# One batch to a step in the scatters, gathers and additions of a two-layer gated attention kernel, with ranking moved to the next frame and the second layer held back by eight slots

### What is the reference?

```python
def _L0_ffn_ref(x, Wg, bg, W1, b1, W2, b2):
    gate_logits = xt @ Wg + bg
    topk_vals, topk_idx = jax.lax.top_k(gate_logits, TOP_K)      # 2 of 8
    topk_w = jax.nn.softmax(topk_vals, axis=-1)
    cw = jnp.zeros_like(gate_logits).at[jnp.arange(T)[:, None], topk_idx].add(topk_w)
    h = jax.nn.relu(jnp.einsum('td,edf->tef', xt, W1) + b1)
    y = jnp.einsum('tef,efd->ted', h, W2) + b2
    out = jnp.einsum('te,ted->td', cw, y)
...
x = x + jnp.tanh(g_xattn[0]) * _L0_xattn_ref(_layernorm(x, axis=-1), ctx_1024, ctx_1024, ...)
x = x + jnp.tanh(g_ffn[0]) * _L0_ffn_ref(_layernorm(x, axis=-1), ...)
x = x + jnp.tanh(g_xattn[1]) * _L1_xattn_ref(_layernorm(x, axis=-1), ctx_1024, ...)   # top 32 of 375 scores
x = x + jnp.tanh(g_ffn[1]) * _L1_ffn_ref(_layernorm(x, axis=-1), ...)                 # best 4 of 16 small experts
```

### Which lines change?

Scatters (PUT), gathers (GET) and additions (ADD) go one batch to a step instead of in three parts of one or two batches. The steps of a return, which were three of gathers and then three of additions, become a run in which the addition of a batch comes in the program right behind the gathers of the batch two on. Three steps of rest behind a dispatch stand where six stood. The ranking of a batch moves from slot 13 of its frame to slot 2 of the next, and a group's dispatch waits for that slot. The attention products (PV0, PV1) wait for the copy of their own last tile, where they waited for the latest one. The second layer is held until the first is past slot 8 of frame 12 instead of slot 0, and the allowance by which TensorE's running sum may lead before no more expert units are taken is 45 instead of 30.

```diff
-PUTS = 3
-REST_B, REST_R, REST_A = 1, 6, 0
+REST_B, REST_R = 1, 3
...
+RANKED, NORMED = 2, 8
 PLAN = (
-    {0: ("Q1",), 1: ("K1",), 2: ("XB",), ... 12: ("GATE2", "Q0"), 13: ("RANK", "BO", "BOX")},
+    {0: ("Q1",), RANKED: ("RANK",), 1: ("K1",), 3: ("XB",), ... 12: ("GATE2", "Q0"), 13: ("BO", "BOX")},
...
-BIAS, BIAS0, FORGET = 30, 30, 300
-HOLD = 12, 0
+BIAS, BIAS0, FORGET = 45, 30, 300
+HOLD = 12, 8
...
-        return not self.slots or self.slots[0] > (FIRST[self.g + 1], SLOTS - 1)
+        return not self.slots or self.slots[0] > (FIRST[self.g + 1] + 1, RANKED)
...
-            self.waiting = [("BASE0", self.g)] + [None] * REST_B + [("BASE", self.g)] + [("PUT", (self.g, i)) for i in range(PUTS)] \
+            self.waiting = [("BASE0", self.g)] + [None] * REST_B + [("BASE", self.g)] + [("PUT", (self.g, i)) for i in range(SIZES[self.g])] \
                 + [("ROWS", self.g)] + [None] * REST_R
...
-            self.waiting = [("GET", (self.g, i)) for i in range(PUTS)] + [None] * REST_A \
-                + [("ADD", (self.g, i)) for i in range(PUTS)]
+            size = SIZES[self.g]
+            self.waiting = [(stage, (self.g, i - ago)) for i in range(size + 2) for stage, ago in (("GET", 0), ("ADD", 2))
+                            if 0 <= i - ago < size]
...
-            def weighted(layer, c, m, k):
+            def weighted(layer, c, m, k, last):
...
-                tk, n = t_turns.at[layer]
+                tk, n = t_turns.at[layer, last]
                 pe.wait_ge(t_copied[tk], n)
...
+                    last = arg * SLOTS + 6 if stage == "PV0" else arg * SLOTS - 1
+                    weighted(layer, int(stage[2]), m, k, last)
...
-                    for b in part_of(g, part):
+                    for b in (FIRST[g] + part,):
                         for at in (b * TOP, b * TOP + 1):
                             pool.indirect_dma_start(mix[at - FIRST[g] * TOP], None, io["tile_out"],
                                                     bass.IndirectOffsetOnAxis(ap=row_of[:, at:at + 1], axis=0))\
...
-                    mine = part_of(g, part)
+                    mine = [FIRST[g] + part]
                     dve.wait_ge(mix_landed[part], due(mix_landed[part], 16 * len(mine) * TOP))
```

More of the change, by code:

```diff
@@ L71 @@
 EARLY = {5: ("PV1",), 12: ("PV0",)}
+RANKED, NORMED = 2, 8
 PLAN = (
[2 rows of a table removed]
+    {0: ("Q1",), RANKED: ("RANK",), 1: ("K1",), 3: ("XB",), 4: ("LN1Q",), 5: ("LN2Q",), 6: ("O", "V01"), 7: ("LN1F", "V2", "XQ"),
[1 row of a table added]
     {0: ("Q1", "HWT0"), 1: ("HWT1", "K1"), 2: ("XB", "VAL"), 6: ("O", "V01"), 7: ("LN1F", "V2"), 8: ("LN2F",),
@@ L121, in has @@
             return n == -1
+        if stage == "RANK":
+            return n >= 2
         if stage in PREP:
@@ L137, in todo @@
                     if self.has(layer, stage):
-                        out.append((layer, stage, n))
+                        out.append((layer, stage, n - 1 if stage == "RANK" else n))
         if not early:
@@ L160, in expert_units @@
         yield [("D", t)]
-def part_of(g, part):
-    first = [FIRST[g] + SIZES[g] * i // PUTS for i in range(PUTS + 1)]
-    return range(first[part], first[part + 1])
 def slots_of(layer):
@@ L174, in slots_of @@
             yield n, slot
-    for n in range(BATCH, BATCH + (1, 2)[layer]):
-        for slot in range(SLOTS if n == BATCH else 3):
+    for n in range(BATCH, BATCH + 2):
+        for slot in range(SLOTS if n == BATCH else (RANKED + 1, 3)[layer]):
             yield n, slot
@@ L232, in due_now @@
 def due_now(back, n, slot):
-    if n + 1 >= BATCH or slot < 8 and n >= 0:
+    if n + 1 >= BATCH or slot < NORMED and n >= 0:
         return True
@@ L486, in build @@
         y_stored = [sem(f"y_stored{k}") for k in both]
-        mix_landed = [sem(f"mix_landed{i}") for i in range(PUTS)]
+        mix_landed = [sem(f"mix_landed{i}") for i in range(GROUP)]
         mix_added = sem("mix_added")
@@ L651, in transposes @@
                 mm.then_inc(t_filled[k], 1)
-                t_turns.at[layer] = k, before + 1
-            def weighted(layer, c, m, k):
+                t_turns.at[layer, g] = k, before + 1
+            def weighted(layer, c, m, k, last):
                 if c == 0:
                     wait_turn(pe, (layer, "V2"), m_evacuated, turns)
-                tk, n = t_turns.at[layer]
+                tk, n = t_turns.at[layer, last]
                 pe.wait_ge(t_copied[tk], n)
@@ L686, in run @@
                 if stage in ("PV0", "PV1"):
-                    weighted(layer, int(stage[2]), m, k)
+                    last = arg * SLOTS + 6 if stage == "PV0" else arg * SLOTS - 1
+                    weighted(layer, int(stage[2]), m, k, last)
                 if stage in ("K0", "K1"):
@@ L1256, in run @@
                         dve.drain()
-                    if part == PUTS - 1:
+                    if part == SIZES[g] - 1:
                         dve.drain().then_inc(mix_added, 1)
```

### Where does the old version spend its time?

The page is one execution under the profiler, slowest core; times in us unless marked ns, Lnnn a source line. Parts: engine busy times, 40 slices in busy tenths (PEclk is TensorE's granted clock), DMA queues, the critical chain, the costliest instruction groups (busy, mean ns, idle before and its releaser), DMA issues.

```text
span 1850.3 us, 30740 instructions
## 1 busy us (share of the span) xinstructions
PE 1437.3 (78%) x9750; PEld 1048.4 (57%) x9750; DVE 1206.0 (65%) x3809; ACT 881.2 (48%) x2662; POOL 902.0 (49%) x1320
## 2 busy tenths in 40 slices
PE   5888869997788678898889467765899876657665
PEld 3656558885554446676666345533677664434443
DVE  2333321002435975578889588999876899999994
ACT  4676734443675435545545254532545443334431
POOL 4666651224664664444445555545444455444442
PEclk9898979998888769999999788876999996877687
DMA  6000047872000303453342100004265410000000
GB/s 208 10 18 10 18 148 267 274 263 93 20 15 9 120 30 120 137 195 117 128 153 68 50 1 12 3 9 134 86 225 182 152 61 6 12 11 3 9 3 5
DMA packets 56932, 156.61 MB, mean 85 GB/s; under 512 B 14946, under 2 KB 36052, under 8 KB 43604
## 3 DMA queue, kind: packets, MB, share of 16 engines
q1 hardware_dynamic: 53700, 147.30, 24.0%
q0 software_dynamic: 3072, 7.34, 1.3%
HBM read 140.20 MB, written 14.42 MB: 84 GB/s over the span
## 4 chain that ended last, share of the span: by engine, by line
PE 33%; DVE 31%; POOL 13%; issue 10%; ACT 7%; POOLq 4%; DVEq 2%; DMA 1%; ACTq 0%
DVE rest L1132 14%; PE mb L785 10%; PE mb L792 8%; DVE tops L1140 8%; POOL etile L977 6%; PE sc L640 5%; POOL rden L984 3%; PE tb L649 2%; DVE tops L1113 2%; POOLq L985 2%; PE mb L766 2%; PE mb L693 2%; DVE tops L1114 2%; POOL w L1045 1%; PE mb L746 1%
## 5 line engine op out<-in xcount | busy, mean ns | idle before, releaser
L994 POOL TENSOR_TENSOR etile<-etile,rest 128x375 f32<-128x375 f32 x224 | 215.1, 982 | 347.4 <-DVE rest L1132 346.5
L977 POOL TENSOR_TENSOR etile<-etile,rden 128x375 f32<-128x375 f32 x448 | 356.0, 816 | 40.4 <-issue 11.8
L1132 DVE MATCH_REPLACE8 rest<-tops,rest 128x375 f32<-128x375 f32 x672 | 354.6, 532 | 0.8 <-issue 0.8
L649 PE MATMUL tb<-ident,etile 128*125 128x128 f32 x1344 | 271.3, 325 | 99.0 <-POOL etile L977 95.8
L649 PEld LDWEIGHTS tb<-ident,etile 128*125 128x125 f32 x1344 | 212.1, 215 | 222.3 <-issue 202.2
L1140 DVE MAX8 tops<-rest 128x8 f32<-128x375 f32 x672 | 332.8, 536 | 0.0
L849 ACT ACTIVATE pT<-tb 125x384 f32<-125x384 f32 x448 | 217.0, 500 | 187.5 <-PE tb L649 185.9
L1110 DVE TENSOR_REDUCE top<-sc 128x2 f32<-128x750 f32 x112 | 104.5, 934 | 256.5 <-PE sc L640 256.1
L785 PE MATMUL mb<-xT,w 128*128 128x128 f32 x1600 | 197.1, 283 | 18.9 <-DVE X L1185 10.7
L785 PEld LDWEIGHTS mb<-xT,w 128*128 128x128 f32 x1600 | 193.0, 199 | 25.2 <-DVE X L1185 11.9
L829 ACT ACTIVATE etile<-sc,negm 128x375 f32<-128x375 f32 x224 | 128.8, 575 | 158.1 <-POOL negm L972 158.0
(11 more groups left out here) (173 smaller groups left out, 2100.0 us busy)
## 6 DMA issues: line engine op xcount, KB each, us to landing
w<-in_w SPq DMA_DIRECT2D x100, 1024.0 KB, 5.0
ctxT<-in_ctxT SPq DMA_DIRECT2D x32, 375.0 KB, 3.0
b<-in_b SPq DMA_DIRECT2D x50, 128.0 KB, 4.3
xrow<-tile_rows SPq DMA_DIRECT2D x50, 128.0 KB, 4.4
tile_out<-yrow SPq DMA_DIRECT2D x50, 128.0 KB, 5.0
tile_rows<-w SPq DMA_DIRECT2D x3, 768.0 KB, 13.4
out_x<-out_row SPq DMA_DIRECT2D x16, 112.0 KB, 1.9
X<-in_x SPq DMA_DIRECT2D x1, 1680.0 KB, 10.5
```

What stands on the lines that cost most here:

```text
L649: mm = pe.transpose(tb[k][0:KCH, t * P:(t + 1) * P], etile[layer][g % RING][:, t * KCH:(t + 1) * KCH], ident[:])
L977: pool.tensor_tensor(e[:], e[:], rden[layer][:, s:s + 1].broadcast_to([P, KEYS]), ALU.mult)\
L994: pool.tensor_tensor(e[:], e[:], rest[(g + i) % RESTS][:], ALU.subtract)
L1132: ins = dve.match_replace(z[:], top[:, 8 * r:8 * r + 8], z[:] if r else e[:], 0.0)
```

### How fast was the old version?

| | before |
|---|---|
| median of 3 runs | 1849.94 us (1848.25 to 1855.5) |
| the profiled execution, its time | 1852.09 us |
| its span | 1850.3 us |
| TensorE matmul busy | 1437.3 us (78%) |
| TensorE weight load busy | 1048.4 us (57%) |
| VectorE busy | 1206.0 us (65%) |
| ScalarE busy | 881.2 us (48%) |
| GpSimd busy | 902.0 us (49%) |
| mean granted TensorE clock | 0.863 of full speed |
| moved by DMA | 156.61 MB |

### What happened to the run time?

The edit saved 1.5% of the run time.

The changed kernel takes 1822.32 us (median of 4 runs, 1821.19 to 1826.76) against 1849.1 us: a ratio of 0.985, 95% interval 0.9817 to 0.9883, or 27 us less. In a later call it took 1825.12 us against 1850.28 us, a ratio of 0.9867 (0.9844 to 0.9891). The forecast was 1832 us, so the direction held and the gain was half as large again as the 18 us forecast.

The account below looks back on a forecast made before the run. From about 580 us VectorE was taken to set the pace, TensorE binding only where expert tiles are dense. The terms summed as 1850 - 13 - 9 - 5 + 8 = 1831 us; the forecast was 1832 us, range 1807 to 1854 us.

Parts of the forecast that it names:

- VectorE's idle time is what can be won: From about 580 us to the end VectorE sets the pace, so the change can win time in which it stands still.
- the hole at the second group's return: Around 1030 to 1050 us: some 20 us lost while GpSimd issues gathers four to a step; 13 us expected back.
- the split gives 9 us elsewhere: One batch per step at the dip at 650 us, the third return and the first: 3 us each, 9 in all.
- ranks and product waits are worth 5 us together: Ranking a frame later and attention products waiting for their own copy, the latter where TensorE binds: a gain of 5 us.
- the later start costs 8 us net: Second layer starts 18 us later; about 7 us and part of the rest come back, leaving 8 us net loss.
- The strongest way to the other side: Whole 18 us delay lost, half the second return's hole stays, TensorE binds 5 us more: about 1860 us; slower given 0.15.

### Why was the prediction right in direction and short in size?

The measured gain is 27 us of 1849 (ratio 0.985, interval 0.9817 to 0.9883). VectorE's busy time hardly moved (1206.0 and 1207.9 us); the main cause is that it stands idle for 27 us less. No single part makes it. Three parts of like size do, each read by undoing it in the changed kernel: moving the ranks to the next frame (1836.6 us without it, against 1825.1 us: 11 us), one batch to a step (1833.9 us against the same 1825.1: 9 us), and the later start of the second layer with the larger allowance (1833.1 us with the old constants, in another call, against 1825.1: 8 us; put alone into the kernel before, the constants gave 1840.1 us against 1848.8: 9 us). The intervals of the first two against the changed kernel touch or barely clear (0.9923, 0.9897 to 0.9948, and 0.9913, 0.989 to 0.9937, against 0.9867, 0.9844 to 0.9891), so that which of them is larger is not settled. The three also lean on each other. In the kernel with the constants and three parts, moving the ranks, with the products' new waits, gained only 4 us (1835.7 us against 1840.1, intervals overlapping) and not 11. There it lengthened TensorE's wait for the first group's scattered rows from 3.65 to 23.30 us; with one batch to a step this wait was 15.53 us already and grew to 24.2.

A frame below is the second layer's work on one batch, 14 slots, timed from VectorE's first maximum over its scores. Frame 0 meets the second group's dispatch and frame 5 its return.

**That VectorE's idle time is what can be won: right.** Its busy time is 1206.0 us before and 1207.9 us after, and the span fell by 25.3 us in the two traces. The premise beside it was too even, though. From 580 us on VectorE was said to be busy for 60 to 70 of 75 us; in five of the sixteen such stretches of the kernel before, from 575 to 1775 us, it is below 60, and while the second group's experts run it sinks to 42:

```profile
725.00:800.00 75.00, 68.58 (x510) 53.83 (x509) 42.42 (x141) 41.12 (x129) 30.67 (x43) 0.98 0.42 137
```

**That the hole at the second group's return came from four gathers to a step, and the split would fill it for 13 us: this step failed in its cause.** The hole had 20.8 us of idle VectorE between 1020 and 1060 us before, with 7.28 us busy in the last slice, and is gone:

```profile
1050.00:1060.00 10.00, 4.98 (x24) 3.19 (x16) 7.28 (x20) 2.07 (x5) 7.11 (x11) 0.67 0.16 46
```

But four gathers to a step were not enough to make it, and one batch to a step not enough to remove it. The other cause is in the program: two steps went by without the second layer, since its slot 8 of frame 5 needs the group's first addition. With one batch to a step but the old start of the second layer, which leaves four such steps, VectorE was still busy for only 5.57, 2.03 and 1.25 us in three slices of 10. With the later start and no such pause, but four gathers to a step and ranks in slot 13, one slice still showed 2.76 us. With the later start and the ranks moved, no slice of the second group's return with four gathers to a step was below 6.35 us, and frame 5 took 89 to 92 us against 88 to 89 with one batch to a step. So at this return the split gave 0 to 4 us in the changed kernel and not 13 (beside ranks in slot 13 it gave 7: frame 5 took 95 us against 101). The prediction laid the whole hole at one door: the row of the wait for landings and the gathers' own time were read, and the program was not asked whether the second layer was in those steps at all. The row was also read too broadly: of its 22.9 us only 5.72 lie in this hole, and 17.2 in the first group's return.

**That the split gives 9 us elsewhere: 7 us at the second dispatch, given back at the third.** With three scatter parts VectorE was busy for 18.6 us between 630 and 660 us, with one batch to a step for 25.7 us. At the third dispatch it costs: frames 8 and 9 of the second layer take 163 to 166 us in the changed kernel and 156 us with three parts. At the first, TensorE waited 24.43 us in one piece where the longest wait had been 6.45; this is mostly the later release of the dispatch, as it was 23.30 us with three parts too. So the split as a whole is worth 9 us where the prediction put 22 in two terms.

**That ranks and product waits are worth 5 us together: undersized, and the wrong row.** Moving the ranks is worth 11 us in the changed kernel, and 4 us with three parts. The prediction took VectorE's 24.1 us of waiting for ranks and called them slack. The cost lay on the other engine, in a line of the same list that was left aside, where TensorE idles ahead of the rank product for 31.4 us in 12 waits, labelled "issue":

```profile
PE mb L738 <- issue: 31.4, 12, 6.7
```

The three longest (5.17, 6.68 and 6.11 us) fall where both layers run. There, VectorE reaches the mask only behind the second layer's selection, 5.4 us after the exponential began, and TensorE, which follows its own order, holds everything behind the rank product back. Moving the product three slots on lets the mask be there first: the wait is gone from TensorE's rows, and frame 6 fell from 82 to 75 or 76 us in every kernel with the ranks moved and the later start, about one such wait. With the ranks in slot 13 again, frames 5 and 6 took 14 us more and the second layer started 10 us later, behind ten short waits of the same kind, while frames 0 to 4 took 7 us less. That this is the waits' doing is read from the traces and not shown apart, since the ranks, the release of the dispatch and one small stage moved together; against it stands frame 7, where a wait of 6.05 us cost only 1 us (73 us against 72). The product waits are worth nothing that shows: with the old ones put back the kernel took 1827.3 us, ratio 0.9846.

**That the later start costs 8 us net: wrong in sign.** With the two constants alone in the kernel before, the second layer started at 591 instead of 568 us, as forecast in kind. Its frames 0 to 4 then took 389 us instead of 425, which is 36 us for 23. So the first layer's eight slots delay the start by 23 us when they run alone, and beside the second layer they cost more than VectorE's own work for them. Why is argued and not shown: both layers share TensorE's order, the score banks and GpSimd. The prediction priced the moved slots by VectorE's busy time, 7 us, and not by the stretch of the frames that they sat in. The hold and the allowance were not run apart; in the listed program the hold moves all the slots, and the allowance only 4 of the second group's 72 expert stages.

**The strongest way to the other side** was 1860 us with the whole delay lost and half the hole left. Half the hole left is what the constants alone showed (10.6 us idle of 30), and a whole hole (21 us) what the old start showed with all else changed; both were faster than the kernel before, by 9 and 16 us.

On the gathers, the Trainium skill (Perfetto Trace Analysis, "DMA Instruction — SWDGE (GPSIMD)") says that the profiled end of such an instruction is the end of descriptor generation and not of the move. The trace agrees: a gather's bar is 0.94 us on GpSimd and its data landed 2.7 us after issue. The Trainium skill (DMA: Bandwidth & Descriptors, "Anatomy of one DMA — SWDGE (gpsimd) path") fits such a transfer by 2.0 us and bytes over 436e3; for a gather of 112 rows of 1 KB that is an estimate of 2.3 us by this page, and the measured 2.7 us decides.

### What carries over to other kernels?

In a static interleaving, list the program's steps before pricing a hole in the trace: a hole can have a pause of the schedule and a bunch of instructions on a helper engine on top of each other, and mending the one that shows in the trace can leave it as it was (here VectorE was busy for 1.25 to 5.57 us of 10 with the pause left in). Read every "issue" wait of TensorE ahead of a tiny matmul as a possible wait for a tiny operand that queues behind other work on another engine, and move the product rather than the operand. A stage that starts later need not lose by its delay: what it no longer runs beside counts too, by the length of its frames and not by one engine's busy time.

### What was not expected of the hardware?

An indirect DMA holds GpSimd for 0.94 us and the next follows 0.30 us later, so four in a row keep the engine for 5 us. At 1001 to 1006 us of the kernel before with only the later start and the larger allowance, that delay passed through GpSimd's small negation, ScalarE and TensorE into an idle VectorE, through four engines, in a slice of 10 us in which TensorE was granted 0.50 of its full clock, its 1.2 GHz level, and was busy for 2.83 us; in the slice before it was busy for 5.56 us and was granted 0.89.

The durations of the second layer's frames repeat within 3 us between runs of one program, while whole runs of one kernel spread by up to 22 us (1824.16 to 1846.26 for the kernel before with the two constants and the ranks moved). The profiled run of that kernel was the fastest of its four. Frame times read from profiles told the parts apart where four timed runs did not; what the slower runs did otherwise is left open, as they have no trace.
